# Values projected transposed for all batches and turned per batch, and a narrower last load in the scores

**Profiler page.** How to read it: one execution, slowest core, us unless ns; L and a number is a source line. 1 busy time by engine, 2 the same in 40 slices (tenths; PEclk the granted TensorE clock), 3 DMA queues, 4 the chain that set the end, 5 groups by cost and what they waited for, 6 DMA issues and landing times.

```text
span 74.5 us, 1500 instructions; the slowest of 8 cores (72.7 to 74.5 us)
## 1 busy us (share of the span) xinstructions
PE 65.7 (88%) x546; PEld 49.4 (66%) x546; DVE 52.0 (70%) x150; ACT 36.9 (49%) x83; POOL 25.2 (34%) x40
## 2 busy tenths in 40 slices
PE   4999999899999999999999999959889989578620
PEld 2385564899968889889678667827677665165500
DVE  1040267599900557799997599999987999999740
ACT  3401007960629972453099637997869873204000
POOL 7800036295498000302032035143222125902500
PEclk9999999999999999999999999999999999999999
DMA  1899999982000000000000000000000000000033
GB/s 14 270 134 273 295 303 315 353 315 83 0 0 0 0 0 9 0 0 4 0 0 9 0 4 0 0 0 0 0 9 0 0 0 0 0 0 0 1 75 76
DMA packets 3137, 4.74 MB, mean 64 GB/s; under 512 B 229, under 2 KB 2041, under 8 KB 3131
## 3 DMA queue, kind: packets, MB, share of 16 engines
q1 hardware_dynamic: 2892, 4.49, 21.1%
q10 hardware_dynamic: 239, 0.16, 0.9%
HBM read 4.37 MB, written 0.28 MB: 62 GB/s over the span
## 4 chain that ended last, share of the span: by engine, by line
PE 59%; DVE 29%; issue 4%; ACT 3%; POOL 1%; DVEq 1%
PE pair L275 14%; PE pair L223 7%; PE pair L229 7%; PE pair L247 5%; PE pair L290 5%; PE pair L255 5%; DVE sl L774 4%; PE pair L345 3%; DVE hq L817 3%; PE pair L303 3%; PE pair L273 3%; DVE sl L778 2%; PE pair L390 2%; DVE sl L788 2%; DVE u L810 2%
## 5 line engine op out<-in xcount | busy, mean ns | idle before, releaser
L223 PE MATMUL pair<-idle 128*128 128x512 bf16 x48 | 16.6, 428 | 0.9 <-DVE idle L825 0.9
L345 PE MATMUL pair<-xdT,w 128*128 128x138 f32 x64 | 10.8, 291 | 1.8 <-DVE sl L778 0.9
L275 PE MATMUL pair<-k,qblk 128*128 128x69 f32 x80 | 12.3, 288 | 0.0
L345 PEld LDWEIGHTS pair<-xdT,w 128*128 128x128 f32 x64 | 9.3, 190 | 4.0 <-DVE sl L778 2.3
L275 PEld LDWEIGHTS pair<-k,qblk 128*128 128x128 f32 x80 | 11.6, 192 | 0.0
L950 POOL TENSOR_TENSOR qblk<-q,small 128x552 f32<-128x552 f32 x6 | 7.5, 1274 | 3.2 <-ACT q L490 3.2
L697 DVE TENSOR_REDUCE mx<-pair 128x5 f32<-128x345 f32 x8 | 4.1, 510 | 5.8 <-PE pair L275 5.8
L529 ACT ACTIVATE sl<-pair,small,taps_w 128x138 f32<-128x138 f32 x16 | 7.2, 461 | 1.6 <-PE pair L345 1.6
L273 PE MATMUL pair<-causal,rows 69*128 69x69 bf16 x40 | 7.9, 198 | 0.0
L223 PEld LDWEIGHTS pair<-idle 128*128 128x128 bf16 x48 | 4.9, 107 | 4.3 <-issue 1.6
L958 POOL TENSOR_TENSOR h<-att,yb 69x256 f32<-69x256 f32 x4 | 2.9, 722 | 13.3 <-DVE att L714 13.2
(11 more groups left out here) (92 smaller groups left out, 124.3 us busy)
## 6 DMA issues: line engine op xcount, KB each, us to landing
xin<-in_x SPq DMA_DIRECT2D x4, 256.0 KB, 6.4
w<-in_w1T SPq DMA_DIRECT2D x1, 1024.0 KB, 11.1
w<-in_w2T SPq DMA_DIRECT2D x1, 1024.0 KB, 12.8
wqk<-in_wqkT SPq DMA_DIRECT2D x1, 512.0 KB, 7.9
wv<-in_wvT SPq DMA_DIRECT2D x1, 256.0 KB, 8.4
fb<-in_bands SPq DMA_DIRECT2D x1, 181.5 KB
big<-in_late SPq DMA_DIRECT2D x1, 162.5 KB, 7.8
out<-res SPq DMA_DIRECT2D x1, 128.0 KB
```

Of the source, the lines that this page charges most:

```text
L223: pe.matmul(bank[at], idle[:].broadcast_to((P, P)), idle[:].broadcast_to((P, 512)), start=True, stop=True, skip_group_check=True)
L275: mm = pe.matmul(bk[:, c * T:(c + 1) * T], qblk[:, m, j, c * P:(c + 1) * P], k[:, m, tok(j)], start=False, stop=c == QC - 1, skip_group_ch ...
L345: mm = pe.matmul(bank[FFN_BANKS[n % len(FFN_BANKS)]][:, 0:width(g)], w1[:, c, m * P:(m + 1) * P], xdT[:, c, toks(g)], start=c == 0, stop=c ...
```

**Timings so far.**

| what | value |
|---|---|
| time, median of 3 runs | 76.58 us (76.52 to 76.84) |
| profiled execution's own time | 76.43 us |
| span in the profile, slowest core | 74.5 us |
| spans of the 8 cores | 72.7 to 74.5 us |
| TensorE busy | 65.7 us (88%) |
| VectorE busy | 52.0 us (70%) |
| ScalarE busy | 36.9 us (49%) |
| GpSimd busy | 25.2 us (34%) |
| granted TensorE clock | 0.995 to 1.0 on all cores |
| chain that ended last | TensorE 59%, VectorE 29%, ScalarE 3% |

**Task.**

```python
# x: (32, 256, 256) float32; two low-pass wavelet levels take 256 tokens to 69
h = tok(x, h0)                                   # (32, 69, 256)
# attention on layernorm(h): 16 heads of 16
qkv = einsum('btc,oc->bto', layernorm(h), W) + b
q, k, v = split_heads(qkv)
wei = softmax(where(causal, q @ k.T / sqrt(16), -inf))
h = h + (wei @ v).merge_heads()
# quantised FFN, hidden size 1024, with a depthwise convolution of 3 taps and silu
h = h + bit_linear(silu(conv(bit_linear(layernorm(h), w1))), w2)
```

**Modification.**

`project_v` now makes the values transposed, with channels on partitions, for all four batches at once, in two banks. ScalarE copies them to the new tile `vT`. `turn_v` then turns them batch by batch: two batches ahead of the loop, two in the middle, where the projections stood. In the scores the last chunk loads 40 columns of `qblk` where it loaded 128, of which 88 were zeros; the tile has no padding any more and the memset of it is gone. ScalarE's first copy to `v` comes after the first `absolute` and the first exponentials.

```diff
-        qblk = sb("qblk", [P, NT, B, QC * P])
+        qblk = sb("qblk", [P, NT, B, FLAT])
+        vT = sb("vT", [P, CK, W])
...
-            def project_v(j):
+            def project_v():
 
+                pe.wait_ge(y_bias, B)
+                for m in range(CK):
+                    for c in range(CK):
+                        mm = pe.matmul(bank[m][:, 0:W], wv[:, c, m * P:(m + 1) * P], xT[:, c], start=c == 0, stop=c == 1)
+                    mm.then_inc(vT_pe, 1)
+
+            def turn_v(j):
+
                 if j == 0:
-                    pe.wait_ge(y_bias, 3)
-                for c in range(CK):
-                    mm = pe.matmul(bank[0][0:T, j % 2 * C:(j % 2 + 1) * C], xT[:, c, tok(j)], wv[:, c], start=c == 0, stop=c == 1)
+                    pe.wait_ge(vT_kept, CK)
+                for m in range(CK):
+                    mm = pe.transpose(bank[0][0:T, j % 2 * C + m * P:j % 2 * C + (m + 1) * P], vT[:, m, tok(j)], idf)
                 mm.then_inc(v_pe, 1)
...
-                    mm = pe.matmul(bk[:, c * T:(c + 1) * T], qblk[:, m, j, c * P:(c + 1) * P], k[:, m, tok(j)],
+                    n = P if c < QC - 1 else LAST
+                    mm = pe.matmul(bk[0:n, c * T:(c + 1) * T], qblk[:, m, j, c * P:c * P + n], k[:, m, tok(j)],
                                    start=False, stop=c == QC - 1, skip_group_check=True)
...
-            project_v(0)
-            project_v(1)
+            project_v()
             turn_scores(0)
+            turn_v(0)
+            turn_v(1)
...
                 if n == UNITS // 2:
                     pe.wait_ge(oT_kept, B // 2)
-                    project_v(2)
-                    project_v(3)
+                    turn_v(2)
+                    turn_v(3)
...
+            def keep_vT(m):
+
+                act.wait_ge(vT_pe, m + 1)
+                act.copy(vT[:, m], bank[m][:, 0:W]).then_inc(vT_kept, 1)
...
             for n in range(4):
                 keep_qk(1, n)
+            keep_vT(0)
+            keep_vT(1)
             act.wait_ge(c_v, 1)
             act.wait_ge(c_half, 1)
-            keep_v(0)
             absolute(0)
             exponentials(0)
+            keep_v(0)
...
-            pool.memset(qblk[:, :, :, FLAT:QC * P], 0.0)
```

More of the change, by code:

```diff
@@ L157, in build @@
         q_dve, q_pool = sem("q_dve"), sem("q_pool")
-        v_pe, v_kept = sem("v_pe"), sem("v_kept")
+        vT_pe, vT_kept, v_pe, v_kept = sem("vT_pe"), sem("vT_kept"), sem("v_pe"), sem("v_kept")
         s_pe, s_max, s_sub, t_pe, p_done = sem("s_pe"), sem("s_max"), sem("s_sub"), sem("t_pe"), sem("p_done")
@@ L690, in fill @@
                 dve.wait_ge(q_kept, 2 * (j // 2) + m + 1)
-                dve.tensor_tensor(qblk[:, m, j, 0:FLAT].rearrange("p (h t) -> p h t", t=T), q[:, m, tok(j)].unsqueeze(1).broadcast_to((P, HT, T)),
+                dve.tensor_tensor(qblk[:, m, j].rearrange("p (h t) -> p h t", t=T), q[:, m, tok(j)].unsqueeze(1).broadcast_to((P, HT, T)),
                                   small[:, HEADS:HEADS + HT].unsqueeze(2).broadcast_to((P, HT, T)), ALU.mult).then_inc(q_dve, 1)
@@ L949, in fill @@
                 pool.wait_ge(q_kept, 2 * (j // 2) + m + 1)
-                pool.tensor_tensor(qblk[:, m, j, 0:FLAT].rearrange("p (h t) -> p h t", t=T), q[:, m, tok(j)].unsqueeze(1).broadcast_to((P, HT, T)),
+                pool.tensor_tensor(qblk[:, m, j].rearrange("p (h t) -> p h t", t=T), q[:, m, tok(j)].unsqueeze(1).broadcast_to((P, HT, T)),
                                    small[:, HEADS:HEADS + HT].unsqueeze(2).broadcast_to((P, HT, T)), ALU.mult).then_inc(q_pool, 1)
```

**Predicted.** TensorE was taken to bound the attention stage from about 13 us, VectorE most of it from near 30 us; +0.05 us there and -0.5 us of VectorE's waits took 76.58 to about 76.1 us, range 75.6 to 76.7 us.

**Effect.** The kernel now needs 0.92% more time.

The kernel became slightly slower: the ratio to the kernel before is 1.0092 (95% interval 1.0055 to 1.0129), 77.39 and 77.43 us against 76.52 to 76.84 us. The median of its five runs, 83.06 us, can't be used: in three of them cores of one die had a mean granted clock of only 0.76 to 0.86, and the comparison leaves those out.

The account below looks back on a forecast made before the run.

Parts of the forecast that it names:

- the price of the smaller load: Scores' last chunk: two passes per unit save 0.12 us, so 0.5 to 0.6 us over five units before the first attended values.
- The row of 133 ns: Profile row of weight loads, read as one of 40 columns at 133 ns, against 193 ns for 128 columns.
- The values' blocks on TensorE: Value projection and turns: 3.47 to about 2.87 us in sum, 0.64 us more before scores 2, 1.24 us less at the middle.
- ScalarE's two new copies: Copies of the new projection, 0.38 us each, said to hide behind the first turn of scores and an idle ScalarE.
- on time at 30 us: First reading of attended values: TensorE gets there 0.0 to 0.1 us late, as the smaller load about pays for the 0.64 us.
- VectorE gives back only its own waits: From the middle on, VectorE returns only its waits for scores, 0.18 us at unit 5 and 0.33 us at unit 7.
- The sum: Whole kernel: +0.05 - 0.5, about -0.45 us, so 76.58 becomes about 76.1 us.
- The other side: Smaller load frees almost nothing, 0.64 us stay ahead of scores 2, VectorE returns only 0.3 us: about 76.9 us; no separate chance.

**Why the prediction was wrong.**

Forecast was 76.1 us, 0.45 us faster. The kernel became 0.9% slower, about 0.7 us (77.4 against 76.7 us), and outside the range of 75.6 to 76.7 us. The offsets that follow are from a core's first query projection.

- **The main cause is the last chunk's load of 40 columns.** With that edit alone, on the kernel before, the kernel took 77.69 us against 76.70 us, ratio 1.0133, about the whole loss. Between weight loads there is a bubble of about 0.13 us going into this one product and another coming out to the turns behind it. With 64 columns they are there, with 72 they are not: 58.79 against 57.01 us to the last result. That TensorE changes there from its form for 128 columns to one for at most 64, and back, is inferred from this step.
- **The step that failed** is the price of the smaller load: it took the difference of two loads' durations, 193 ns against 133 ns, as the pass's saving, 0.12 us per unit, and thus 0.5 to 0.6 us before the first attended values. The load did shrink, to 114 ns. But the unit got 0.115 us longer: with this edit alone unit 7 is 0.92 us late after eight units. The saving was real for a wider load: with 72 columns the two loads are 48 ns shorter each (145 against 193 ns) and a unit is 0.086 us shorter, 0.69 us over eight. The row of 133 ns was misread as well: it is a load of 69 columns over 40 partitions, from the last turn of scores, and not one of 40 columns. Its 1.2 us of idle time before seven loads, in the same row, was a sign that loads of different forms don't follow each other freely.
- **The values' blocks on TensorE were right.** Said was 0.64 us more ahead of scores 2, the scores of the third unit. With the values' part alone (all of the change but the narrow load) scores 2 was 0.61 us later, by the start of VectorE's pass for their largest (offset 11.67 against 11.06 us). In its pieces one error met another: four turns of values took 0.58 us, not 0.50 us, and the next mask's product 0.04 us, not 0.14 us. ScalarE's two new copies did hide: the turns of values follow the turn of scores without a gap.
- **TensorE was not on time at 30 us.** Said was 0.0 to 0.1 us late, by setting the smaller load's gain against the values' cost. Both were losses: at unit 5 the kernel after is 1.26 us late, 0.62 us of it from the values and 0.65 us from the narrow load, each measured alone.
- **VectorE gives back only its own waits: right in kind, a little too large.** Said was 0.18 + 0.33 us. From unit 5 to unit 7 the kernel after made up 0.39 us of its 1.26 us delay; the wait at unit 5 stayed, 0.17 us, as nothing had made TensorE earlier there. With the values' part alone 0.41 us were made up, and the rest of what the middle block saves TensorE went into waiting for VectorE at the last turn of scores, 1.03 us against 0.16 us; in the kernel after, where the narrow loads take TensorE's time, that wait is 0.63 us.
- **The sum.** 0.62 + 0.65 - 0.39 us is about the 0.87 us that stay at the end. The two parts don't add there: 0.20 and 0.92 us alone, 0.87 us together. With the narrow load alone VectorE waits 0.60 us for the scores of unit 7, and the lighter middle closes that wait, so that it is gone in the kernel after.
- **The other side was named but underpriced**: a smaller load that frees nothing, 76.9 us. It cost instead of freeing nothing.

**What to carry to other kernels.**

In this kernel a shorter float32 weight load paid with 72 columns and cost with 64 and 40. Ahead of narrowing one product among wide ones, look whether it falls to 64 columns or fewer, and read the shape and the idle time of the row that a price is taken from, not only its mean. With no change to the values, padding from 40 to 72 columns turned a loss of 1.3% into a gain of 0.9%; 72 columns together with the new values were not tried. And where work is taken off TensorE while VectorE sets the pace, ask what the new wait does to the clock, for a shorter stream can come out slower: with the values' part alone the kernel took 77.53 us, on cores that a halved clock had cost 1.2 to 2.5 us.

**What the runs showed of the hardware that was not expected.**

- One product of 64 or 40 loaded columns among products of 128 left about 0.13 us between weight loads each way (with 64 columns 0.24 and 0.26 us from load to load, against 0.11 and 0.13 us with 72). A like gap stood in the kernel before: the first product of a unit's scores, behind a turn whose load covers 40 partitions or behind values of 32 columns, shows 0.14 us for its mask in the chain, the others 0.03 or 0.04 us.
- With the values' part alone, one wait of 1.03 us on TensorE was followed by a granted clock of 0.50 on five of eight cores, on four of them for over 5 us and on the fifth, 1.6 us after the wait's end, for about 3.4 us; the other three had the same wait and kept their clock. It cost such a core 1.2 to 2.5 us. With four idle matmuls in the wait no core of the profiled run fell. The wait alone does not decide it, and what does was not tried.
- In five of the seven kernels' traces one or more cores come to the first query projection 1.2 to 2.8 us after the others, and they set the time. On core 1 of the kernel before the low-pass matmuls took 5.08 us, on core 0 3.85 us; the cause was not looked for. Differences of a few tenths of a microsecond are better read from offsets within a core than from the span.
